# Turning quantised rows by DMA instead of TensorE in an attention and feed-forward layer

## What was changed

TensorE's transposes of quantised rows are gone. A DMA on SyncE's queue turns them as 16-bit words, one for the input rows (with their scale columns) and two for the gelu rows of a tile; ScalarE casts from SBUF. The calls of ScalarE move (`h_behind`), the sums of VectorE stand behind `c21_first` in all stages but the last, the scale of the weights is formed behind the third block of scores of its tile, the weights are read back in pairs of rows, and the first eight tiles of input are loaded into contiguous staging rows.

```diff
-def t_first(i):
-    return [("h", i - 1, 0)] if i % 2 == 0 and i >= 4 else []
-def t_behind(i, sup):
-    ...
+H_BEHIND = {1: [0], 2: [1], 3: [2, 3]}
+H_SLOW = {1: {5: [0], 6: [1], 7: [2, 3]}, 2: {3: [0, 1, 2, 3]}}
+def h_behind(i, sup):
+    if i == 0:
+        return []
+    return H_SLOW.get(i, H_BEHIND).get(sup, [])
...
         def estage(k):
-            g = 4 + k // 2
-            return efm_all[:, 4 * (k % 2):4 * (k % 2 + 1), 512 * g:512 * (g + 1)].bitcast(F32)
+            lo = 24576 + 2048 * k if k < 4 else 16384 + 2048 * (k - 4)
+            return big[:, lo:lo + 2048].bitcast(F32)
...
             def w2_load(n):
-                q.dma_start(w2half(n).rearrange("p (g w) -> p g w", g=2),
+                q.dma_start(w2half(n).rearrange("p (g w) -> p g w", g=4),
                             w2q_h[n // 2, 1024 * (n % 2):1024 * (n % 2 + 1), :].rearrange(
-                                "(g p r) c -> p g (r c)", g=2, p=128)).then_inc(s_w2[n // 2], 16)
+                                "(g p r) c -> p g (r c)", g=4, p=128)).then_inc(s_w2[n // 2], 16)
+            def x_turn(i):
+                q.wait_ge(s_xq, i + 1)
+                if i:
+                    q.wait_ge(s_f, pf.index[i - 1, 4] + 1)
+                q.dma_start_transpose(x_t.bitcast(I16).rearrange("p (w t) -> p w t", w=5),
+                                      xq_tm.bitcast(I16)).then_inc(s_xt, 16)
+            def h_turn(i, half):
+                q.wait_ge(s_hq, 4 * i + 2 * half + 2)
+                if i:
+                    q.wait_ge(s_hc, 2 * i - 1 + half)
+                q.dma_start_transpose(h_t(half).bitcast(I16).rearrange("p (w t) -> p w t", w=8),
+                                      hq8[:, 2048 * half:2048 * (half + 1)].bitcast(I16)).then_inc(s_ht[half], 16)
...
             for n in range(6):
                 w2_load(n)
+            x_turn(0)
             q.wait_ge(s_exp, n_exp)
             y1_load(4)
             y1_load(5)
@@
             y1_load(6)
             y1_load(7)
-            for n in range(NT):
-                q.wait_ge(s_out, n + 1)
-                q.dma_start(out[...], y1t(n % NY)).then_inc(s_outst[n % NY], 16)
-                if n % 2:
-                    for k in (n + 7, n + 8):
+            for s in range(NP + 2):
+                a, b = 2 * s, 2 * s + 1
+                if s < NP:
+                    x_turn(b)
+                if s >= 2:
+                    out_store(a - 4)
+                    out_store(a - 3)
+                    for k in (a + 4, a + 5):
                         if k < NT:
                             y1_load(k)
+                if s < NP:
+                    h_turn(a, 0)
+                    h_turn(a, 1)
+                    if a + 2 < NT:
+                        x_turn(a + 2)
+                    h_turn(b, 0)
+                    h_turn(b, 1)
...
+            def by_twos(to, words):
+                return q.copy(to.rearrange("p (w r t) -> p w r t", w=4, r=2),
+                              words.bitcast(I8).rearrange("p (w t r) -> p w r t", w=4, r=2))
             def x_out(i):
-                by_fours(("x", i), xq_fm(i % 2))
+                q.wait_ge(s_xt, 16 * (i + 1))
+                by_twos(xq_fm(i % 2), x_t[:, 0:512]).then_inc(s_xf, 1)
             def h_out(i, k):
-                if i >= 2:
-                    q.wait_ge(s_fsum, 4 * (i // 2))
+                half, p = k // 2, i // 2
+                if k % 2 == 0:
+                    q.wait_ge(s_ht[half], 16 * (i + 1))
+                if k == 0 and p:
+                    q.wait_ge(s_fsum, 4 * p)
+                    q.wait_ge(s_pr, 7 * p if i % 2 else 7 * p - 5)
+                to = fm(("A11", "A12", "A21", "A22")[2 * (i % 2) + half])
+                done = by_twos(to[:, 1024 * (k % 2):1024 * (k % 2 + 1)],
+                               h_t(half)[:, 512 * (k % 2):512 * (k % 2 + 1)])
+                if k % 2:
+                    done.then_inc(s_hc, 1)
...
             def copies(i, sup):
-                for key in t_behind(i, sup):
-                    ...
+                for k in h_behind(i, sup):
+                    h_out(i - 1, k)
+                if sup == 6 and i + 1 < NT:
+                    x_out(i + 1)
...
             # VectorE, scores of tile o
+                    if o in SCALE_AT and s == 1:
+                        w = SCALE_AT.index(o)
+                        v.wait_ge(s_wabs, 32 * (w + 1))
+                        v.reduce_sum(csum[:, w:w + 1], colab[w], axis=AXX).then_inc(s_csum, 1)
+                    if o in SCALE_AT and s == 2:
+                        scale(SCALE_AT.index(o))
...
             # VectorE, stage s
-                if 1 <= s <= NP:
+                if s == NP:
                     fsums(p)
                 if s >= 2:
                     final(done)
@@
                 if 1 <= s <= NP:
                     c21_first(p)
+                if 1 <= s < NP:
+                    fsums(p)
...
             # TensorE
+                    if o in SCALE_AT and s == 2:
+                        scale_sum(SCALE_AT.index(o))
...
             def mm1(i, half):
                 xf = xq_fm(i % 2)
-                t.wait_ge(s_tc, tc.index["x", i] + 1)
+                t.wait_ge(s_xt, 16 * (i + 1))
+                if half == 0:
+                    t.wait_ge(s_xf, i + 1)
...
                         if d == 7:
                             mm.then_inc(s_f, 1)
-                    transp_behind(i, sup)
```

More of the change, by code:

```diff
@@ L13 @@
 I8 = mybir.dt.int8
+I16 = mybir.dt.int16
 AF = mybir.ActivationFunctionType
@@ L284, in build_nc @@
         s_encld = [sem(f"s_encld{j}") for j in range(8)]
+        s_xt = sem("s_xt")
+        s_xf = sem("s_xf")
+        s_ht = [sem(f"s_ht{j}") for j in range(2)]
+        s_hc = sem("s_hc")
         s_est = [sem(f"s_est{j}") for j in range(8)]
@@ L312, in build_nc @@
         s_brow = sem("s_brow")
-        s_idf = sem("s_idf")
         s_bias = sem("s_bias")
@@ L433, in build_nc @@
         s3t = med[:, 28672:29696].bitcast(F32)
-        xq_tm = med[:, 33792:34944]
-        xf0 = med[:, 34944:36096]
-        xf1 = big[:, 14336:15488]
+        xq_tm = med[:, 33792:34432]
+        x_t = med[:, 34432:35072]
+        xf0 = med[:, 35072:36096]
+        xf1 = big[:, 14336:15360]
         xq8 = xq_tm[:, 0:512].bitcast(I8)
-        identf = med[:, 36096:36352].bitcast(F32)
         b1r = med[:, 36352:37376]
@@ L444, in xq_fm, with h_t @@
             return xf1 if sl else xf0
+        def h_t(half):
+            return med[:, 37376 + 1024 * half:38400 + 1024 * half]
         def y1t(sl):
@@ L541, in build_nc @@
                     su.add((o, s), len(su.index) % NS)
-                fills = [("W", w) for w in range(2) if o == SCALE_AT[w]]
-                fills += [("S", o, s) for s in range(ns)]
+                fills = [("S", o, s) for s in range(ns)]
+                if o in SCALE_AT:
+                    fills.insert(3, ("W", SCALE_AT.index(o)))
                 if o % 4 == 3 and o + 1 < NT:
@@ L553, in build_nc @@
                         freed[key] = (s_cp, n_cp)
-            if o == NT:
-                t_out(("x", 0))
             for s in range(nsup_of(o) if o < NT else 1):
@@ L576, in build_nc @@
                 pf.add((i, sup), sup % NSB)
[L577 to L580, removed]
-                for key in t_behind(i, sup):
-                    t_out(key)
-        h_done = {(i, k): (s_tp, tb.index["h", i, k] + 1) for i in range(NT) for k in range(4)}
         def w_src(n):
@@ L594, in enc_stage @@
             def enc_stage(k):
-                q.dma_start(estage(k), enc[128 * k:128 * (k + 1), :].rearrange("p (a b) -> p a b", a=4)).then_inc(
-                    s_est[k], 16)
+                q.dma_start(estage(k), enc[128 * k:128 * (k + 1), :]).then_inc(s_est[k], 16)
             q.dma_start(ident[:, :], identi[:, :]).then_inc(s_ident, 16)
@@ L635, in w2_load, with out_store @@
             def w2_load(n):
-                q.dma_start(w2half(n).rearrange("p (g w) -> p g w", g=2),
+                q.dma_start(w2half(n).rearrange("p (g w) -> p g w", g=4),
                             w2q_h[n // 2, 1024 * (n % 2):1024 * (n % 2 + 1), :].rearrange(
-                                "(g p r) c -> p g (r c)", g=2, p=128)).then_inc(s_w2[n // 2], 16)
+                                "(g p r) c -> p g (r c)", g=4, p=128)).then_inc(s_w2[n // 2], 16)
[11 more added lines that the diff above has]
+                                      hq8[:, 2048 * half:2048 * (half + 1)].bitcast(I16)).then_inc(s_ht[half], 16)
+            def out_store(n):
+                q.wait_ge(s_out, n + 1)
+                q.dma_start(out[128 * ORDER[n]:128 * (ORDER[n] + 1), :], y1t(n % NY)).then_inc(s_outst[n % NY], 16)
             y1_load(0)
@@ L647, in sync_prog @@
             for d in range(8):
-                q.dma_start(w1pairs(d), w1q_h[512 * (d // 4):512 * (d // 4 + 1), :].rearrange(
-                    "(p r) c -> p r c", r=4)[:, d % 4, :]).then_inc(s_w1[d], 16)
```

(68 more changed lines are left out.)

## What the kernel has to compute

```python
def attn(x, R):                                  # x: (8, 4096, 1024) f32
    scores = einsum('bnd,bmd->bnm', einsum('bnd,de->bne', x, R), x)
    A = softmax(scores + causal_mask, axis=2)
    return einsum('bnm,bmd->bnd', A, x)

def bitlinear(x, W, b):
    w_scale = clip(mean(abs(W)), 1e-5)
    Wq = clip(round(W / w_scale), -1, 1) * w_scale
    x_scale = clip(max(abs(x), axis=-1), 1e-5)
    xq = clip(round(x * (127 / x_scale)), -128, 127) * (x_scale / 127)
    return xq @ Wq.T + b

x = layernorm(x + attn(x, R))
h = gelu(bitlinear(x, W1, b1))                   # W1: (4096, 1024)
x = layernorm(x + bitlinear(h, W2, b2))          # W2: (1024, 4096)
```

## Where the time went without the edit

| what | before |
|---|---|
| time, median of three runs | 1563.54 us |
| time of the profiled execution | 1560.42 us |
| its span on the slowest core | 1558.9 us |
| TensorE (PE) busy | 1516.6 us, 97% |
| VectorE (DVE) busy | 924.4 us, 59% |
| ScalarE (ACT) busy | 659.3 us, 42% |
| turns of 32-bit words on TensorE (L1376) | 320 instructions, 60.7 us busy |
| casts of turned rows on ScalarE (L788) | 80 instructions, 1007 ns each |
| first bias matmul of the second tile (L1420) | starts at 664.49 us |
| DMA traffic of the loads around it | ends near 671 us |
| chain that ended last | PE 93%, DMA 2%, issue 2%, ACT 2%, DVE 1% |

### Its profile

One profiled execution on the slowest core, in us unless ns is written; L12 is line 12 of the kernel. 1 busy time (PEld: TensorE's weight loads), 2 busy tenths in 40 slices (PEclk: granted clock), 3 DMA queues, 4 the chain that ended last, 5 costly groups with the idle time before them and its releaser, 6 DMA issues.

```text
span 1558.9 us, 24790 instructions; the slowest of 8 cores (1553.6 to 1558.9 us)
## 1 busy us (share of the span) xinstructions
PE 1516.6 (97%) x7988; PEld 730.4 (47%) x7988; DVE 924.4 (59%) x1787; ACT 659.3 (42%) x1078; POOL 237.6 (15%) x268
## 2 busy tenths in 40 slices
PE   6999999999999999999999999999999999999996
PEld 3454445544544545444444444444444444444443
DVE  1433355553554454368767866876876776687654
ACT  4466554535323423453443434344244344434422
POOL 1100001112344341010101110111110111111100
PEclk9999999999999999999999999999999999999999
DMA  8988578973344339950422421431342342241111
GB/s 240 229 244 214 153 207 227 251 187 118 113 129 147 121 102 258 263 128 15 101 64 54 108 75 35 108 95 25 98 99 54 66 109 68 41 109 41 21 35 54
DMA packets 58542, 187.27 MB, mean 120 GB/s; under 512 B 6704, under 2 KB 10800, under 8 KB 58416
## 3 DMA queue, kind: packets, MB, share of 16 engines
q1 hardware_dynamic: 29632, 88.68, 18.4%
q0 software_dynamic: 16256, 51.39, 17.4%
q10 hardware_dynamic: 12528, 45.62, 9.5%
HBM read 146.87 MB, written 45.09 MB: 123 GB/s over the span
## 4 chain that ended last, share of the span: by engine, by line
PE 93%; DMA 2%; issue 2%; ACT 2%; DVE 1%; SPq 0%; ACTq 0%; DVEq 0%; POOLq 0%
PE bank L1428 28%; PE pav L1469 24%; PE bank L1335 14%; PE pav L1359 13%; PE bank L1319 6%; PE bank L1376 2%; PE bank L1297 2%; PE bank L1420 1%; PE bank L1307 1%; PE bank L1285 1%; DMA med<-w2t 1%; DMA big<-enc 1%; DMA w1q_h<-med 1%; ACT med L811 0%; ACT junk L767 0%
## 5 line engine op out<-in xcount | busy, mean ns | idle before, releaser
L1335 PE MATMUL bank<-big,med 128*128 128x512 bf16 (+3 forms) x1152 | 252.5, 364 | 1.4 <-DVE med L969 1.4
L1428 PE MATMUL bank<-big 128*128 128x512 fp8e4 x1024 | 236.7, 379 | 0.0
L1428 PE MATMUL bank<-big,med 128*128 128x512 fp8e4 x1024 | 236.4, 379 | 0.0
L1359 PE MATMUL pav<-big,med 128*128 128x512 bf16 x1056 | 233.1, 379 | 1.5 <-ACT med L775 1.5
L1469 PE MATMUL pav<-big,med 128*128 128x512 fp8e4 x1024 | 228.8, 379 | 1.1 <-DVE med L1114 0.9
L833 ACT ACTIVATE big<-bank,stats 128x512 f32<-128x512 f32 x128 | 88.0, 688 | 301.8 <-PE bank L1428 225.9
L1469 PE MATMUL pav<-big 128*128 128x512 fp8e4 x768 | 173.6, 379 | 0.9 <-ACT med L915 0.9
L1359 PEld LDWEIGHTS pav<-big,med 128*128 128x128 bf16 x1056 | 102.7, 98 | 121.7 <-issue 2.1
L1335 PEld LDWEIGHTS bank<-big,med 128*128 128x128 bf16 x1152 | 107.6, 99 | 103.5 <-issue 5.1
L1469 PEld LDWEIGHTS pav<-big,med 128*128 128x128 f16 x1024 | 100.0, 98 | 119.0 <-issue 2.0
L1428 PEld LDWEIGHTS bank<-big,med 128*128 128x128 bf16 x1024 | 96.9, 98 | 107.0 <-issue 7.2
(11 more groups left out here) (119 smaller groups left out, 1687.7 us busy)
## 6 DMA issues: line engine op xcount, KB each, us to landing
med<-w1t SPq DMA_DIRECT2D x33, 512.0 KB, 8.2
y1pre_h<-med ACTq DMA_DIRECT2D x32, 512.0 KB, 5.3
med<-w2t SPq DMA_DIRECT2D x31, 512.0 KB, 4.4
med<-y1pre_h SPq DMA_DIRECT2D x24, 512.0 KB, 4.7
med<-enc POOLq DMA_DIRECT2D x24, 512.0 KB, 6.4
med<-b2r_i POOLq DMA_DIRECT2D x24, 512.0 KB, 5.4
out<-med SPq DMA_DIRECT2D x24, 512.0 KB, 2.9
med<-w1t ACTq DMA_DIRECT2D x18, 512.0 KB, 8.7
```

The lines of the kernel that those rows point to most:

```text
L1335: mm = t.matmul(b[:, 0:w], encR(e)[:, 128 * (qi % 4):128 * (qi % 4 + 1)], efm(e, 512 * s, 512 * s + w), start=(e == 0), stop=(e == 7))
L1359: mm = t.matmul(pav[:, 512 * hf:512 * (hf + 1)], AT_sb(p)[:, 128 * n:128 * (n + 1)], etm(bb)[:, 512 * hf:512 * (hf + 1)], start=(last == 1 ...
L1428: mm = t.matmul(bank[pf.slot[i, sup]][:, :], xf[:, 128 * d:128 * (d + 1)], w1tb(d)[:, 512 * sup:512 * (sup + 1)], start=False, stop=(d == 7))
```

## A guess before measuring

TensorE was taken to bound the kernel (busy 1516.6 of 1558.9 us). From 1563.5 us: stages -6, weight scales -6, first rows -1, second input turn +8, tail +3, given as about 1558 us, range 1528 to 1588.

## On the chip

Change in run time: +0.28%.

The changed kernel takes 1568.37 us (median of seven runs) against 1563.54 us for the kernel before in the same session. The ratio is 1.0028, with a 95% interval of 1.0015 to 1.004: slower by 0.28% (4.8 us between the two medians). The profiled execution has a span of 1566.4 us against 1558.9 us on its slowest core, core 0 in both.

A forecast was written before the change was run, and what follows sets the result against it.

The forecast's parts named there:

- A pair of transposes costs the path 0.22 us, a stage could last 53.5 us: Feed-forward stage: each pair delays the next matmul 0.22 us, so the 55.83 us stage loses about 2.3 us without transposes.
- The late sums take 1.9 us of the 2.3 us back: Third product of a feed-forward stage: waits 1.9 us for the third gelu sum; net gain 0.4 us a stage, 6 in all.
- Weight scales 6.1 us less, start of the kernel 1 us less: Single effects: the 6.1 us wait for the weight scales goes; larger runs for the first rows give 1 us.
- The second input turn queues behind loads, a loss of 8 us: Second tile's input turn: weight loads end near 671 us, its matmuls start at 664.5; loses 8 us with landing and cast.
- The tail, a loss of 3 us: In the tail, turn and casts before the last sums cost 3 us.
- The sum: Whole kernel: 1563.5 - 6 - 6 - 1 + 8 + 3, given as about 1558 us.
- The strongest way to the other side, turns of 10 us by DMA that stall ScalarE each stage: DMA turns take 10 us, not 4; ScalarE stalls before each stage's third gelu; 2 us more a stage give 1590 us.
- If the sums come in time, about 1525 us: Feed-forward stages: if the gelu sums are ready in time for the third product, the kernel takes about 1525 us.

## Afterwards

### Why the prediction was wrong

The forecast was 1558 us, with faster as the likeliest outcome (0.5); the kernel became 0.28% slower. Its range of 1528 to 1588 us held the time, its direction did not.

The main cause of the measured outcome is that the transposes taken off TensorE came back as waits for data that now arrive later, in two places. In 13 stages the third block product waits 1.86 to 2.22 us for the sums of gelu blocks, 25.1 us in all; with the sums alone put back ahead of the normalisation, the waits vanish and the kernel is 16.1 us faster than the changed one. At the start of the feed-forward layer the first two input turns are late, and 16.6 us are lost; with these turns issued ahead of part of the loads, 8.4 us come back. With both put right the kernel takes 1542.2 us, 24.4 us less than the changed one and 1.3% less than the kernel before. Against these losses stand 33.2 us less TensorE work and the removed wait for the weight scales.

Point by point:

- *A pair of transposes costs the path 0.22 us, a stage could last 53.5 us.* Right: with the sums put back, an undisturbed stage lasts 53.54 us.
- *The late sums take 1.9 us of the 2.3 us back.* Right, to the tenth: the wait is 1.86 us in most stages, the stage 55.56 us where about 55.4 was forecast. The net gain of such a stage is 0.27 us, where 0.4 was forecast. Fourteen stages gained 4.80 us (6 us were forecast for all sixteen), but 3.81 of it came in one stage, the only one without the wait, so that the nearness of the two sums is in part luck. The wait also needs ScalarE's later squares, as forecast: the late sums in the kernel before, with turns on TensorE, cost nothing (ratio 1.0007).
- *Weight scales 6.1 us less, start of the kernel 1 us less.* Together 4.4 us by the end of attention, not 7. The start went the other way: ScalarE began at 7.54 us instead of 6.52, and the first score matmul came 0.8 us later. No gain from the larger runs is seen there.
- *The second input turn queues behind loads, a loss of 8 us.* This is the step that failed, a term with the right mechanism and half the size. The first stage became 12.96 us longer, and the first input turn, which the sum had left out, was late as well, 3.61 us: 16.6 us in place of 8. In this stretch the waits of TensorE rose from 3.5 to 17.3 us (10.0 and 3.5 of these for the two turns), and the granted clock added 3.9 us, as the two halves behind these two waits took 9.60 and 8.47 us instead of 7.08; the transposes that are gone from this stretch too give some of it back. Before the change its largest wait was 0.94 us. The forecast took the end of the traffic (671 us) plus landing and cast. From 664.5 to 671 us are 6.5 us, so the term left 1.5 us for landing and cast, although the forecast put a landing at 4 us and a cast at 1.0; and it priced neither the first turn nor the clock.
- *The tail, a loss of 3 us.* The last stage and the tail together changed by 0.12 us. From the last two products of the last full stage to the end 47.17 us were needed instead of 45.33, so the tail cost about 1.8 us, and the stage before it paid for that.
- *The sum.* The terms as written, 1563.5 - 6 - 6 - 1 + 8 + 3, give 1561.5 us; 1558 was a slip of addition. With the right addition the forecast would still have been a gain, of 0.1%. What turned it into a loss, by the spans of the two profiled executions, are the terms that came out worse: by 8.6 us at the start of the feed-forward layer, 2.6 us by the end of attention and 1.2 us in the stages, against 2.9 us that the last stage and the tail came out better.
- *The strongest way to the other side, turns of 10 us by DMA that stall ScalarE each stage.* Not what happened. The median gelu turn lands after 3.3 us, less than the 4 us estimated. It does happen in single stages: with the sums put back, one gelu turn held ScalarE for 14.83 us on the slowest core and its stage took 64.7 us instead of 53.5. In the changed kernel little of this is seen: on its slowest core twelve of the thirteen stages with the wait for the sums take 55.55 to 55.84 us, and one 57.60.
- *If the sums come in time, about 1525 us.* With the sums put back the kernel took 1550.5 us. The loss at the start of the feed-forward layer stayed, and late gelu turns made the fourteen stages take 766.2 us on the slowest core, against 752.4 on the fastest; the forecast had put the first at 8 us and left the second out.

On the queue, the Trainium skill, *DMA: Bandwidth & Descriptors*, section *Queues, rings and completion order*, says that each DMA engine takes the descriptors of a queue in ring order. The trace agrees: the second input turn, issued behind ten loads, was cast about 7 us after its issue ended, and its wait, between 9.1 and 14.4 us on the eight cores, was between 2.6 and 7.2 us when six of the loads were put behind it.

On the price of a turn, the Trainium skill, *VectorE: DVE Perf Modes*, section *The three transpose paths*, gives 1309 ns for a 128x128 block by DMA and 390 ns on TensorE, and its *Rules for kernel authors* prefer TensorE where PSUM will do. In this case both are cheaper than that: eight blocks of 16-bit words land in 3.3 us, about 0.4 us a block, in one transfer; the same half of a gelu tile took two pairs of 32-bit transposes, 0.44 us of TensorE's path. The measurement decides on the sizes; the preference for TensorE is borne out here as far as latency goes, 0.44 against 3.3 us.

### What to carry to other kernels

Work moved off the bounding engine is worth only what its results' new arrival times allow: list for each consumer when its input is ready in the new order of every engine, and compare that with when the faster engine will ask for it. A move that costs nothing alone (the sums, 0.65 us of slack) can cost 1.9 us a stage beside a second one that uses up the same slack. A latency-critical transfer put on a queue that also carries bulk loads can inherit their backlog, here at the change from attention to the feed-forward layer (a wait of 10.0 us), and a lower clock behind a wait of TensorE can add to its price (here 1.39 and 2.52 us).

### What the hardware showed that was not expected

- A turn by DMA is cut very small: 96 turns brought the packets from 58,542 to 148,139, and those under 512 B from 6,704 to 95,792, about 930 a turn. The DMA engines' busy share rose from 0.31 to 0.46 over the fourteen stages, although the bytes to and from HBM stayed the same (146.87 MB read, 45.09 MB written).
- With turns by DMA, and with the waits for the sums gone and that for the second input turn smaller, the cores drift apart: their spans are 1553.6 to 1558.9 us before the change, 1555.8 to 1566.4 us in the changed kernel, and 1517.3 to 1540.6 us with the sums early again and the first turns ahead of loads. In the last, the stage with the longest wait for a gelu, held up by a late turn, took 59.3 us on the slowest core, against 53.5 without such a wait. The kernel is as slow as its unluckiest core, so of 32.7 us gained by this on the mean of the cores (1561.3 to 1528.6 us in the profiled executions), only 25.8 us reached the slowest (1566.4 to 1540.6 us).
- Not every wait lowers the clock: in the changed kernel's slowest core the product behind twelve of the thirteen waits for the sums (1.86 to 2.15 us) took its usual 3.61 us, and behind the longest (2.22 us) 5.30 us, at a granted clock of 0.68 between 771.6 and 777.0 us.
